# Seven groups of expert sums split between VectorE and GpSimd in a two-layer attention and expert kernel

**Profiler page.** One profiled execution on the slowest core, in us unless ns is written; L12 is line 12 of the kernel. 1 busy time (PEld: TensorE's weight loads), 2 busy tenths in 40 slices (PEclk: granted clock), 3 DMA queues, 4 the chain that ended last, 5 costly groups with the idle time before them and its releaser, 6 DMA issues.

```text
span 360.6 us, 5160 instructions
## 1 busy us (share of the span) xinstructions
PE 311.9 (87%) x1888; PEld 138.9 (39%) x1888; DVE 266.7 (74%) x710; ACT 161.7 (45%) x182; POOL 47.6 (13%) x38
## 2 busy tenths in 40 slices
PE   6638999999879899965499988998999989999990
PEld 2223445776437257621232122232223333454630
DVE  5737653338874789898499999989998723589795
ACT  5202878651206772201014477557466899202100
POOL 4200010001201921020005714000000100011001
PEclk9965999999969999999579999999999999999996
DMA  6680251000400000338300000240000000000001
GB/s 166 179 200 15 70 179 31 1 2 1 115 2 16 0 0 3 91 83 225 83 15 2 4 10 0 65 117 0 5 0 8 2 4 2 0 0 1 2 0 58
DMA packets 13656, 15.83 MB, mean 44 GB/s; under 512 B 3648, under 2 KB 11584, under 8 KB 13632
## 3 DMA queue, kind: packets, MB, share of 16 engines
q1 hardware_dynamic: 12048, 10.12, 10.8%
q10 hardware_dynamic: 1584, 5.38, 4.9%
HBM read 6.46 MB, written 0.52 MB: 19 GB/s over the span
## 4 chain that ended last, share of the span: by engine, by line
PE 39%; DVE 32%; issue 10%; DMA 7%; ACT 5%; SPq 5%; POOL 2%; POOLq 0%; DVEq 0%; ACTq 0%
PE pairs_ps L564 27%; DVE mx L1061 13%; DMA qT<-qpl 5%; PE out_ps L564 5%; SPq L433 4%; PE misc_ps L564 3%; DVE mx L1065 3%; ACT pT L861 3%; DVE oR L1110 1%; PE pairs_ps L733 1%; PE misc_ps L733 1%; DVE bn L958 1%; DMA qT<-mpl 1%; DVE pT L1103 1%; DVE Z L948 1%
## 5 line engine op out<-in xcount | busy, mean ns | idle before, releaser
L861 ACT ACTIVATE pT<-pairs_ps 128x1024 f32<-128x1024 f32 (+1 forms) x96 | 93.6, 1025 | 75.9 <-PE pairs_ps L564 75.5
L1061 DVE TENSOR_REDUCE mx<-pairs_ps 128x2 f32<-128x1024 f32 x64 | 74.3, 1213 | 1.8 <-PE pairs_ps L564 1.6
L564 PE MATMUL pairs_ps<-experts,hid 128*128 128x128 f32 (+1 forms) x352 | 62.0, 333 | 0.2 <-ACT pT L861 0.2
L564 PEld LDWEIGHTS pairs_ps<-experts,hid 128*128 128x128 f32 x352 | 45.3, 192 | 17.3 <-issue 16.7
L500 POOL TENSOR_TENSOR rstd<-var,consts 128x4 f32<-128x4 f32 x14 | 14.6, 1042 | 251.1 <-DVE var L968 128.9
L564 PE MATMUL pairs_ps<-XT,experts 128*128 128x512 f32 x96 | 46.1, 622 | 0.4 <-DVE mx L1065 0.4
L564 PE MATMUL misc_ps<-ones,zeros 128*128 128x512 bf16 x100 | 32.7, 415 | 3.3 <-POOL ones L552 2.5
L1065 DVE TENSOR_REDUCE mx<-pairs_ps 128x8 f32<-128x616 f32 x32 | 23.7, 794 | 14.0 <-PE pairs_ps L564 13.8
L564 PE MATMUL out_ps<-pT,V 128*9 128x512 f32 x256 | 32.3, 594 | 0.3 <-issue 0.3
L528 POOL TENSOR_SCALAR pT<-pT 77x1024 f32<-77x1024 f32 x8 | 23.3, 2930 | 49.4 <-ACT pT L861 49.4
L564 PE MATMUL pairs_ps<-ones,zeros 128*128 128x512 bf16 x94 | 27.0, 421 | 0.7 <-DVE identb L1297 0.5
(11 more groups left out here) (169 smaller groups left out, 314.5 us busy)
## 6 DMA issues: line engine op xcount, KB each, us to landing
qT<-qpl SPq DMA_DIRECT2D x36, 128.0 KB, 2.8
kT<-kpl SPq DMA_DIRECT2D x12, 128.0 KB, 2.5
experts<-in_f ACTq DMA_DIRECT2D x3, 417.0 KB, 4.8
experts<-in_f ACTq DMA_DIRECT2D x2, 514.0 KB, 5.4
experts<-in_f0y ACTq DMA_DIRECT2D x2, 512.0 KB, 5.0
wb<-in_wb ACTq DMA_DIRECT2D x1, 640.0 KB, 4.0
X<-in_x SPq DMA_DIRECT2D x2, 256.0 KB, 3.9
trig<-in_trig ACTq DMA_DIRECT2D x1, 512.0 KB, 5.1
```

The source lines that it names most:

```text
L564: return nc.tensor.matmul(out, lhsT, rhs, start=start, stop=stop)
L861: nc.scalar.activation(pT[n % PT_BUFS][0:rows_, 2 * (p % 2):2 * (p % 2) + 2, :], pair_ps(step)[0:rows_, :, :], ACT.Exp, scale=SCALE[layer] ...
L1061: V_.tensor_reduce(mx[k][:, t, :, i], ps[:, :, :], AX.X, ALU.max).then_inc(pairs.read_sem(step), 1)
```

**Old kernel.**

| | before |
|---|---|
| time, median of 3 runs | 361.36 us (361.35 to 362.37) |
| span of the profiled execution | 360.6 us |
| TensorE matmuls | 311.9 us busy, 87% |
| VectorE | 266.7 us busy, 74%, 710 instructions |
| ScalarE | 161.7 us busy, 45% |
| GpSimd | 47.6 us busy, 13%, 38 instructions |
| chain that ended last | TensorE 39%, VectorE 32%, issue 10%, DMA 7% |

**Task.**

```python
# layer 0, experts: top 2 of 8
h = jnp.square(jax.nn.relu(jnp.einsum('nd,edh->enh', xf, w1)))
y = jnp.einsum('enh,ehd->end', h, w2)
y_sel = y[idx_f, jnp.arange(N)[:, None]]
out = jnp.einsum('nk,nkd->nd', w_f, y_sel)
...
# layer 1, cross-attention: the result is added and normed
z = jnp.einsum('bhqk,bhkd->bhqd', attn, v).reshape(B, Sq, D)
x = z + decoded
...
# layer 1, experts
routed = jnp.zeros_like(shared)
for e in range(E):
    routed = routed + h @ W2_experts[e] * w[:, e:e + 1]
out = x + (shared + routed).reshape(Bb, Tt, C)
return _rmsnorm(out, norm2_w)
```

**Change tried.** The steps FY 1 0, FY 1 1, FY 1 2 and the four of RO 0 are listed in `POOL_SUMS`. In these VectorE multiplies the whole unit by the broadcast gates in one instruction into one of two buffers, `weighed`, and releases the unit. GpSimd adds the products to `X` (two adds of 128x512) or `ACC` (four adds of 128x256). For the second half of an RO, VectorE waits for GpSimd's sum ahead of `bn_stats`. In the other nine groups VectorE waits for its own earlier result tile by tile, not for the last instruction of a round; so does `STAT` for its statistics. The tiles of values have a pitch of 16 elements a head, not 32, which frees the room for the buffers. The counting semaphores of the query and key parts become one semaphore a step, with the same order.

```diff
+VALUE_PITCH = 16
+POOL_SUMS = steps_of_set("""
+    FY 1 0, FY 1 1, FY 1 2, RO 0 0 0, RO 0 0 1, RO 0 1 0, RO 0 1 1
+""")
-        V = pair("V", [P, T, H, VW])
-        Vc = [pair(f"Vc{l}", [P, H, VW]) for l in range(2)]
+        V = pair("V", [P, T, H, VALUE_PITCH])
+        Vc = [pair(f"Vc{l}", [P, H, VALUE_PITCH]) for l in range(2)]
+        weighed = [sb(f"weighed{i}", [P, 2, N]) for i in range(2)]
...
 # GpSimd
+            def FY(step, b, k):
+                if step not in POOL_SUMS:
+                    return
+                pool.wait_ge(*pairs.read(step))
+                for s in last_pool_sum(step):
+                    pool.wait_ge(*pool_sum(s))
+                n = summed.index(step)
+                link(tt(X[b][:, :, :], X[b][:, :, :], weighed[n % 2][:, 0, :].rearrange("p (t d) -> p t d", t=T), ALU.add))
+                tt(X[b][:, :, :], X[b][:, :, :], weighed[n % 2][:, 1, :].rearrange("p (t d) -> p t d", t=T),
+                   ALU.add).then_inc(done["SUMP"], 1)
+
+            def RO(step, b, pr, half):
+                if step not in POOL_SUMS:
+                    return
+                pool.wait_ge(*pairs.read(("SO", b)))
+                pool.wait_ge(*pairs.read(step))
+                n = summed.index(step)
+                if half:
+                    pool.wait_ge(*(pool_sum(("RO", b, pr, 0)) if ("RO", b, pr, 0) in POOL_SUMS else pairs.read(("RO", b, pr, 0))))
+                acc = ACC[b][:, 2 * pr:2 * pr + 2, :]
+                products = weighed[n % 2][:, :, :].rearrange("p u (k d) -> p u k d", d=P)
+                for k in range(E // 2):
+                    last = tt(acc, acc, products[:, :, k, :], ALU.add)
+                    if k < E // 2 - 1:
+                        link(last)
+                last.then_inc(done["SUMP"], 1)
...
 # VectorE
             def FY(step, b, k):
+                if step in POOL_SUMS:
+                    weigh(step, gw[b][:, :, 2 * k:2 * k + 2].rearrange("p t u -> p u t"))
+                    return
+                for s in last_pool_sum(step):
+                    dve.wait_ge(*pool_sum(s))
...
                 for u in range(2):
                     e = 2 * k + u
                     for t in range(T):
+                        if u:
+                            dve.wait_ge(dve_chain, first[t])
                         last = accumulate(ps[:, u, t * P:(t + 1) * P], gw[b][:, t, e:e + 1], X[b], t)
-                    if u == 0:
-                        link(last)
+                        if u == 0:
+                            first.append(mark(last))
...
+            def weigh(step, weights):
+                n = summed.index(step)
+                if n >= 2:
+                    dve.wait_ge(*pool_sum(summed[n - 2]))
+                dve.wait_ge(*pairs.full(step))
+                view = "p u (k d) -> p u k d"
+                tt(weighed[n % 2][:, :, :].rearrange(view, d=P), pair_ps(step)[:, :, :].rearrange(view, d=P),
+                   weights.unsqueeze(3).broadcast_to([P, 2, T, P]), ALU.mult).then_inc(pairs.read_sem(step), 1)
...
             def RO(step, b, pr, half):
+                if step in POOL_SUMS:
+                    weigh(step, gw[b][:, 2 * pr:2 * pr + 2, E // 2 * half:E // 2 * (half + 1)])
+                else:
...
                 if half == 1:
+                    if step in POOL_SUMS:
+                        dve.wait_ge(*pool_sum(step))
                     for t in (2 * pr, 2 * pr + 1):
-                        last = V_.bn_stats(bn[b][:, t, :], ACC[b][:, t, :])
-                    link(last)
+                        tile_stats[b][t] = mark(V_.bn_stats(bn[b][:, t, :], ACC[b][:, t, :]))
```

More of the change, by code:

```diff
@@ L48, with steps_of, steps_of_set @@
 COLS = ("bq0", "bk0", "bq1", "bk1")
+def steps_of(text):
+    rows_ = [line for line in text.splitlines() if not line.strip().startswith("#")]
+    entries = [entry.split() for entry in " ".join(rows_).split(",") if entry.strip()]
+    return [tuple(int(w) if w.isdigit() else w for w in entry) for entry in entries]
+def steps_of_set(text):
+    return set(steps_of(text))
 ORDER = """
@@ L134 @@
 FIRST_PRODUCTS = 2
[L137 to L141, removed]
 BORROW = set(steps_of(BORROWING))
@@ L338, in small_ps @@
             return pairs_ps[pairs.buf(step)][:, 0, :] if step in BORROW else misc_ps[:, :]
-        kinds = {"NORM": "normed", "NORMR": "scaled", "QHI": "query_high", "QMID": "query_mid", "QLO": "query_low",
-                 "KHI": "key_high", "KMID": "key_mid", "KLO": "key_low", "CHI": "context_high", "CMID": "context_mid",
-                 "CLO": "context_low", "CV": "context_values", "MCH": "max_parts", "SQA": "act_squares",
+        kinds = {"NORM": "normed", "NORMR": "scaled", "CV": "context_values", "MCH": "max_parts", "SQA": "act_squares",
                  "SQD": "dve_squares", "RT": "router_diffs", "RTE": "router_exps",
@@ L345, in build @@
                  "FIN1": "cross_attended", "SUM": "rotations_summed", "REST": "pool_rests", "PV": "pv", "NORMSTATS": "stats", "RSTD": "rstds",
+                 "SUMP": "pool_sums",
                  "OUTV": "out_rows", "GUARDP": "pool_guarded", "GUARDD": "dve_guarded", "OCA": "act_out_ps_read", "OCD": "dve_out_ps_read"}
         done = {k: sem(f"{n}_done") for k, n in kinds.items()}
-        base = {"NORMSTATS": "STAT", "RSTD": "STAT", "OUTV": "OUT", "QHI": "QS", "QMID": "QS", "QLO": "QS",
-                "KHI": "KP", "KMID": "KP", "KLO": "KP", "CHI": "CKV", "CMID": "CKV", "CLO": "CKV"}
+        base = {"NORMSTATS": "STAT", "RSTD": "STAT", "OUTV": "OUT"}
+        split_steps = [s for s in schedule if s[0] in ("QS", "KP", "CKV")]
+        part_sems = {s: [sem("_".join(map(str, s)).lower() + f"_{part}_done") for part in ("high", "mid", "low")] for s in split_steps}
+        summed = [s for s in schedule if s in POOL_SUMS]
         seen, nth = {}, {}
@@ L353, in build, with part, pool_sum, last_pool_sum @@
             nth[step] = seen[step[0]]
+        def part(i, *step):
+            return part_sems[step][i], 1
+        def pool_sum(step):
+            return done["SUMP"], summed.index(step) + 1
+        def last_pool_sum(step):
+            same = [s for s in summed if s[:2] == step[:2]]
+            if step in schedule:
+                same = [s for s in same if schedule.index(s) < schedule.index(step)]
+            return same[-1:]
         def after(kind, *args):
@@ L367, in planes_of @@
         def planes_of(step):
-            return (kpl[step[1]], "K", step[1:]) if step[0] == "KP" else (qpl[step[2]], "Q", step[1:])
+            return kpl[step[1]] if step[0] == "KP" else qpl[step[2]]
         def squared(b, e):
@@ L455, in QS @@
                 sp.wait_ge(queries_blank, b + 1)
-                stack(sp, qT[b], qpl[b], Q_PART, N, after("QHI", layer, b), after("QMID", layer, b), after("QLO", layer, b),
+                stack(sp, qT[b], qpl[b], Q_PART, N, part(0, "QS", layer, b), part(1, "QS", layer, b), part(2, "QS", layer, b),
                       q_stacked[b])
@@ L461, in KP @@
                     return
-                stack(sp, kT[b], kpl[b], K_PART, N, after("KHI", b), after("KMID", b), after("KLO", b), k_stacked[b])
+                stack(sp, kT[b], kpl[b], K_PART, N, part(0, "KP", b), part(1, "KP", b), part(2, "KP", b), k_stacked[b])
             def CKV(step, layer):
-                stack(sp, kTc[layer], cpl[layer], K_PART, B * CP, after("CHI", layer), after("CMID", layer), after("CLO", layer),
-                      c_stacked[layer])
+                stack(sp, kTc[layer], cpl[layer], K_PART, B * CP, part(0, "CKV", layer), part(1, "CKV", layer),
+                      part(2, "CKV", layer), c_stacked[layer])
             def MTR(step, layer, b, c):
@@ L530, in rotation @@
             def rotation(step):
-                planes, c, args = planes_of(step)
-                b = args[-1]
+                planes = planes_of(step)
+                b = step[-1]
                 pool.wait_ge(*pairs.read(step))
                 tt(turned[b][:, :], turned[b][:, :], rest[b][:, :], ALU.add).then_inc(done["SUM"], 1)
-                pool.wait_ge(*after(c + "HI", *args))
+                pool.wait_ge(*part(0, *step))
                 tt(rest[b][:, :], turned[b][:, :], planes[0][:, :], ALU.subtract).then_inc(done["REST"], 1)
-                pool.wait_ge(*after(c + "MID", *args))
-                tt(planes[2][:, :], rest[b][:, :], planes[1][:, :], ALU.subtract).then_inc(done[c + "LO"], 1)
+                pool.wait_ge(*part(1, *step))
+                tt(planes[2][:, :], rest[b][:, :], planes[1][:, :], ALU.subtract).then_inc(part_sems[step][2], 1)
             def KP(step, b):
@@ L546, in QS @@
                     rotation(step)
-            parts = {"STAT": STAT, "NORM": NORM, "FIN1": FIN1, "QS": QS, "KP": KP, "ST": ST}
+            def FY(step, b, k):
[23 more added lines that the diff above has]
+                last.then_inc(done["SUMP"], 1)
```

(91 more changed lines are left out.)

**Effect.** Run time went up by 1.9%.

The changed kernel took 368.78 us (median of 4 runs, 367.98 to 369.77) against 361.87 us (4 runs, 361.35 to 363.54) for the kernel before. The ratio is 1.0189, 95% interval 1.0157 to 1.0221: it is 6.9 us slower. The forecast was 363.9 us, between 361.6 and 365.8.

A forecast was written before the change was run, and what follows sets the result against it. The prediction took VectorE's order and its waits to set the pace in the two stretches touched. It summed 361.4 + 1.2 (first stretch) + 1.5 (second) - 0.2 (tile waits) = 363.9 us, between 361.6 and 365.8.

The forecast's parts named there:

- The group between the clamps: First stretch, FY 1 0 between first and second clamp: last clamp about 2.5 us later, 0.2 us of slack, so +2.3 us.
- The 1.2 us that FY 1 1 was to give back: First stretch, FY 1 1 on VectorE ahead of the norm TensorE waits for: moving its sum gives 1.2 us back.
- The RO groups: Second stretch: VectorE waits for GpSimd's last two sums, the multiplication frees TensorE's unit late, TensorE loses about 1.5 us.
- The tile waits: Last groups: waiting tile by tile returns perhaps 0.2 us.
- The sum itself: First stretch's net of +1.2 us, from +2.3 us, 1.2 us given back by FY 1 1 and little more by FY 1 2.
- The way to the other side: Clamps absorbed before the norm chain, DMA waits or TensorE's slack hide late sums: 360.0 us; chance of faster 0.15.

**Why the prediction was wrong.**

The prediction had the direction, slower, and two of the three places. It added 2.5 us and the kernel lost 6.9 (361.87 to 368.78 us); the time came out 4.9 us above the 363.9 that it named.

**The main cause.** The additions that moved to GpSimd made other engines wait: TensorE for GpSimd's clamps, VectorE for GpSimd's last sum and with it TensorE again, and they slowed a norm on VectorE. In one place TensorE's clock fell behind the wait. With none of the seven groups' sums on GpSimd, and all else of the change kept, the kernel took 361.2 us at a ratio of 0.9985 to the kernel before, and its span was 359.5 us against 367.9. Those 8.4 us can be placed by the starts of GpSimd's rows for the norms, which every kernel has: 5.4 us lie between GpSimd's first clamp and the next norm (the group FY 1 0), 1.15 us between that norm and the second one behind it (the group FY 1 1), and 2.4 us in the last stretch, from the norm r1 of batch 1 to the last norm (the RO groups), less 0.55 us from the start and the long middle.

- **The group between the clamps: said +2.3 us, measured +5.4.** The step that failed was to price it as a delay of GpSimd that passes through the last clamp, with nothing in the sum for TensorE's clock. The two adds took 2.95 us, not 2.5. They delayed the second clamp, and TensorE stood still for 3.35 us waiting for it. The last clamp, which the prediction took for the gate, held nothing up: in the kernel before the last product started as TensorE's own four matmuls ahead of it ended (at 127.87 us), and in the changed kernel the last clamp had ended 3.27 us before the product started. Behind the wait for the second clamp TensorE's granted clock was 0.50, the lower level, and four products took 3.35 us instead of 1.98. With 14 products of zeros in the wait the clock stayed at 1.00 and the stretch from the first clamp to the next norm fell from 22.16 to 19.72 us; with the group back on VectorE it was 16.77 us. So 2.44 us are the clock and 2.95 us the adds. The Trainium skill, "TensorE: Matmul & The Clock Gate", section "What's actually happening", says that "the default state is throttled, and activity releases the throttle"; this trace agrees, with 0.50 behind the 3.35 us of no products and 1.00 once they are filled.
- **The 1.2 us that FY 1 1 was to give back: measured as a loss of 1.15 us.** VectorE did save it (1.22 us against 2.42). But the norm behind ran together with GpSimd's adds and took 3.29 us instead of 1.11. With the adds held until the norm was over it took 1.12 us, which shows the cause. Even so the stretch was only back at 24.17 us, that of the kernel with no sum on GpSimd (24.13). In the kernel before, the norm ended at 141.42 us and TensorE's own row ahead of the transposes at 141.34 (137.61 plus 3.73): VectorE's saving had nothing to win there. The second failed step was to read an instruction's place ahead of the norm as its price. The Trainium skill, "GPSIMD Engine Reference", section 1 "Specifications", lists GpSimd's SBUF interfaces as shared with VectorE, with contention for instructions in a 2-port mode or with two SBUF inputs. The trace agrees for two inputs: a tensor_tensor of 128x4 with both inputs in SBUF took 0.41 us beside an RO sum, not 0.16, while the multiplication out of PSUM took 1.23 us beside the adds and 1.22 without them. In which mode the norm's tensor_scalar ran no row shows; it slowed threefold.
- **The RO groups: said +1.5 us, measured +2.4.** Here the mechanism was right: VectorE waits for the last of two sums in a row, the multiplication that frees a PSUM unit is late, and TensorE waits for that unit, 2.33 us. The size was off. A group's four adds took 3.13 us, not 2.8, and the delays added up to 4.1 us at that multiplication, once the earlier shift of 5.1 us is taken off (340.50 against 331.31), where 3.1 had been forecast. With these groups on VectorE the last stretch took 35.11 us, with them on GpSimd 37.49.
- **The tile waits: said 0.2 us, measured 0.5 in the last stretch.** A group went from 2.54 to 2.16 us, and the last norm came 17.52 us behind the start of TensorE's row of 32 products, where it had come 18.03 us behind it.
- **The sum itself.** For the first stretch it carried +1.2 us, where its own terms, 2.3 less 1.2 and a little more, give 1.1 or less.
- **The way to the other side** asked that TensorE's slack hide the sums. TensorE had none: the waits of 3.35 and 2.33 us are in the trace.

**One experiment hid its own answer.** With FY 1 0 back on VectorE the kernel still took 368.8 us. The 5.4 us were won behind the first clamp, and in the last stretch TensorE waited 2.66 us and fell to 0.50, which made that stretch 41.14 us, not 37.49. With the wait filled by 11 products of zeros the same stretch took 37.83 us and the kernel 365.8 us, at a ratio of 1.0124 and not 1.0224; these two intervals overlap, so it is the stretches that show it. Time alone would have cleared the group that cost most.

**What to carry to other kernels.**

Before work moves to an engine with a low busy share, look for what that engine does at just that place in its order, and who waits for it: an 18% busy GpSimd can still be the one whose clamp TensorE waits for. Price a new wait of TensorE as the wait plus, where the clock falls behind it, the slow rows that follow, and a saving on VectorE only as far as the consumer is not held by its own queue. When an experiment leaves the total where it was, compare stretches between fixed marks in the traces before calling the edited part innocent.

**What the runs showed of the hardware that was not expected.**

- GpSimd's adds of 128x512 f32 side by side with VectorE made four tensor_scalar of 128x128 f32 take 3.29 us instead of 1.11, in every run in which they overlapped (3.29 to 3.31 us), and a clamp of VectorE 1.18 us instead of 0.68. GpSimd lost nothing beside the norm: a pair of adds took 2.62 us there and 2.61 us where VectorE stood idle for all but the last 0.4 us. Between the clamps a pair took 2.95 us.
- VectorE's clamps were also slow in places where no add ran, only GpSimd's own clamp: 0.93 us in the changed kernel, and 1.54 us in the one with the RO groups back on VectorE. In the kernel before, all four ran beside GpSimd's clamps and took 0.68 to 0.72 us. What parts these cases stays open.
- The clock did not follow one length of wait. In the last stretch it stayed at 1.00 behind a wait of 2.33 us and fell to 0.50 behind one of 2.66 us. Between the clamps it fell during or just behind 3.35 us. What that cost differs too: 2.44 us in the changed kernel, and 1.64 us with the RO groups back on VectorE (21.36 less 19.72). What decides between such cases stays open.
